# Recurrent layers: one scan over 2048 elements per key channel in place of eight scans over 256

### What is the reference?

```python
# recurrent layer: 4 sequences, 256 steps, 32 heads of 8 key channels x 8 value channels
def step(s, rkvw):
    r_t, k_t, v_t, w_t = rkvw
    a = k_t[:, :, :, None] * v_t[:, :, None, :]
    out = jnp.einsum('bhk,bhkd->bhd', r_t, u * a + s)
    return (a + w_t[:, :, :, None] * s, out)
_, outs = jax.lax.scan(step, s0, xs)
...
# L1: keys and values of the audio context
a = _layer_norm(audio_kv, ln_gamma, ln_beta)
K = (a @ Wk.T).reshape(B, Ta, HEADS, HEAD_DIM).transpose(0, 2, 1, 3)
V = (a @ Wv.T).reshape(B, Ta, HEADS, HEAD_DIM).transpose(0, 2, 1, 3)
```

### What does the change do?

The 8 value channels are laid end to end, and one scan of 2048 elements runs over them. The state starts anew at each multiple of 256: there the factor is zero and the added term is the initial state. The other products are shifted by one element. For this ScalarE writes, for each key channel, the 8 initial states into the product tile AK and a copy of the decay row, repeated 8 times, into a new tile WREP (scan_inputs); WREP has one buffer and shares its place with one of the X5 tiles. For channels 1 to 7 this waits for the scan of the channel before. The audio values move to TensorE's step 0 and the audio keys to its step 1, and ScalarE takes them out in its steps 1 and 2. In li = 0 the 16 key parts are spread as 0, 0, 3, 3, 3, 3, 2, 2 over the steps, not two per step, and the sum of the coefficients moves to step 2.

```diff
+KEYS_A = 16
+KEY_STEPS = ((0, 0, 3, 3, 3, 3, 2, 2), (2,) * 8)
+COEF_AT = (2, 1)
...
-        RK, T1, GB = fm(4), fm(3), fm(3)
+        RK, T1, GB = fm(4), fm(4), fm(3)
         AK = fm(1)
         MK = [fm(8), fm(0)]
-        SS = AR[:, 5 * 2048:5 * 2048 + 2056].rearrange("p (d t) -> p d t", d=S)
+        SS = fm(5)
+        WREP = fm(3)
...
+        def key_parts(li, k):
+            first = KEYS_A * li + sum(KEY_STEPS[li][:k])
+            return range(first, first + KEY_STEPS[li][k])
...  TensorE
-                    pe.wait_ge(g_ready, 4)
-                    for pair in range(4):
-                        audio_values(pair)
-                    for q in range(4):
-                        audio_keys(q)
 
                 for n, k in enumerate((0, 1, 2, 3, 4, 5, "bonus", 6, 7)):
...
+                    if li == 0 and n == 0:
+                        pe.wait_ge(at_ready, 4)
...
                     if k == 0:
                         pe.wait_ge(g_ready, 4 * (li + 1))
                         if li == 0:
-                            pe.wait_ge(k1_out, 4)
-                    if k != "bonus":
-                        for f in range(PER_STEP):
-                            key_part(KEYS_A * li + PER_STEP * k + f)
-                    if k == 1:
+                            for pair in range(4):
+                                audio_values(pair)
+                    if li == 0 and k == 1:
+                        for q in range(4):
+                            audio_keys(q)
+                    if li == 0 and k == 2:
+                        pe.wait_ge(k1_out, 4)
+                    if k == COEF_AT[li]:
                         pe.wait_ge(coef_rk, li + 1)
...
+                    if k != "bonus":
+                        for n_ in key_parts(li, k):
+                            key_part(n_)
...  ScalarE (after the last of its tanh rows, gate_th)
-                def first_state(k):
-                    nc.scalar.copy(SS[:, :, 0], S0[:, S * k:S * k + S]).then_inc(state0, 1)
+                def scan_inputs(k):
+                    if k == 0:
+                        act.wait_ge(mix_scaled, 20 * (li + 1))
+                        act.wait_ge(x5_ready, 20 * (li + 1))
+                        act.wait_ge(moved["w"], 128 * (li + 1))
+                    else:
+                        act.wait_ge(scanned, 8 * li + k)
+                    nc.scalar.copy(AK[:, :, 0], S0[:, S * k:S * k + S]).then_inc(scan_in, 1)
+                    nc.scalar.copy(WREP[:, :, 1:T], WS[:, k, 0:T - 1].unsqueeze(1).to_broadcast([P, S, T - 1])
+                                   ).then_inc(scan_in, 1)
+
+                nc.scalar.activation(WREP[:, :, 0], EPSC[:, 0:1].to_broadcast([P, S]), ACT.Copy, scale=0.0)
+                scan_inputs(0)
                 if li == 0:
                     context_rows()
...
-                first_state(0)
                 for k in range(S):
                     nc.scalar.activation(RK[:, k, :], RS[:, k, :], ACT.Copy,
                                          scale=VEC[:, li, UCOL + k:UCOL + k + 1]).then_inc(coef_ru, 1)
-                if li == 0:
-                    for pair in range(4):
-                        audio_values(pair)
-                    for q in range(4):
-                        audio_keys(q)
-                else:
+                scan_inputs(1)
+                if li == 1:
                     bias_rows(0, 3)
                 for k in range(1, S):
-                    act.wait_ge(read_out, 8 * li + k)
-                    first_state(k)
+                    if k + 1 < S:
+                        scan_inputs(k + 1)
+                    if li == 0 and k == 1:
+                        for pair in range(4):
+                            audio_values(pair)
+                    if li == 0 and k == 2:
+                        for q in range(4):
+                            audio_keys(q)
                     if k == 3:
                         act.wait_ge(coef_sum, li + 1)
                         nc.scalar.copy(CF[:, :], banks[4][:, 0:T]).then_inc(coef_ready, 1)
-                    for f in range(PER_STEP):
-                        key_out(KEYS_A * li + PER_STEP * (k - 1) + f)
+                    keys_out(k - 1)
...  VectorE
                 def scan(k):
-                    for d in range(S):
-                        nc.vector.tensor_tensor_scan(SS[:, d, 1:T + 1], WS[:, k, :], AK[:, d, :],
-                                                     S0[:, S * k + d:S * k + d + 1], ALU.mult,
-                                                     ALU.add).then_inc(scanned, 1)
+                    dve.wait_ge(scan_in, 2 * (8 * li + k + 1))
+                    nc.vector.tensor_tensor_scan(slot(5), slot(3), slot(1), EPSC[:, 0:1], ALU.mult,
+                                                 ALU.add).then_inc(scanned, 1)
...
                 def outer(k):
-                    nc.vector.tensor_tensor(AK, VS, KS[:, k, :].unsqueeze(1).to_broadcast([P, S, T]),
+                    nc.vector.tensor_tensor(AK[:, :, 1:T], VS[:, :, 0:T - 1],
+                                            KS[:, k, 0:T - 1].unsqueeze(1).to_broadcast([P, S, T - 1]),
                                             ALU.mult).then_inc(outer_dve, 1)
...
                 def readout(k):
-                    dve.wait_ge(scanned, 64 * li + 8 * (k + 1))
-                    dve.wait_ge(state0, 8 * li + k + 1)
+                    dve.wait_ge(scanned, 8 * li + k + 1)
...
-                    nc.vector.tensor_tensor(MK[k % 2], SS[:, :, 0:T],
+                    nc.vector.tensor_tensor(MK[k % 2], SS,
                                             RS[:, k, :].unsqueeze(1).to_broadcast([P, S, T]),
                                             ALU.mult).then_inc(read_out, 1)
```

More of the change, by code:

```diff
@@ L43 @@
 QUARTERS = (0, 2, 1, 3)
-PER_STEP = 2
-KEYS_A = PER_STEP * S
+KEYS_A = 16
+KEY_STEPS = ((0, 0, 3, 3, 3, 3, 2, 2), (2,) * 8)
+COEF_AT = (2, 1)
 def build_program(nc, x_in, ctx_in, mask_in, prev_in, s0_in, const_in, wrk_in, vec_in, veca_in,
@@ L215, in build_program @@
         moved = {n: sem(f"moved_{n}") for n in ("w", "k", "v", "r", "a0", "a1")}
-        coef_ru, coef_rk, coef_sum, coef_ready, bonus_ready, state0, outer_dve, scanned, read_out, summed = (
-            sem(n) for n in ("coef_ru", "coef_rk", "coef_sum", "coef_ready", "bonus_ready", "state0", "outer_dve",
+        coef_ru, coef_rk, coef_sum, coef_ready, bonus_ready, scan_in, outer_dve, scanned, read_out, summed = (
+            sem(n) for n in ("coef_ru", "coef_rk", "coef_sum", "coef_ready", "bonus_ready", "scan_in", "outer_dve",
                              "scanned", "read_out", "summed"))
@@ L1084, in rwkv, with keys_out @@
                     take(q, TH, ACT.Tanh, scale=0.5).then_inc(gate_th, 1)
-                def first_state(k):
-                    nc.scalar.copy(SS[:, :, 0], S0[:, S * k:S * k + S]).then_inc(state0, 1)
+                def scan_inputs(k):
[8 more added lines that the diff above has]
+                                   ).then_inc(scan_in, 1)
+                def keys_out(k):
+                    for n in key_parts(li, k):
+                        key_out(n)
+                nc.scalar.activation(WREP[:, :, 0], EPSC[:, 0:1].to_broadcast([P, S]), ACT.Copy, scale=0.0)
+                scan_inputs(0)
                 if li == 0:
@@ L1109, in rwkv @@
                         nc.scalar.copy(CF[:, :], banks[4][:, 0:T]).then_inc(coef_ready, 1)
-                    for f in range(PER_STEP):
-                        key_out(KEYS_A * li + PER_STEP * (k - 1) + f)
-                for f in range(PER_STEP):
-                    key_out(KEYS_A * li + PER_STEP * (S - 1) + f)
+                    keys_out(k - 1)
+                keys_out(S - 1)
                 for q in range(2):
@@ L1469, in rwkv @@
                 outer(0)
-                dve.wait_ge(moved["w"], 128 * (li + 1))
                 for k in range(S):
```

### Where does the old version spend its time?

How to read it: one execution, slowest core, us unless ns; L and a number is a source line. 1 busy time by engine, 2 the same in 40 slices (tenths; PEclk the granted TensorE clock), 3 DMA queues, 4 the chain that set the end, 5 groups by cost and what they waited for, 6 DMA issues and landing times.

```text
span 1238.9 us, 21056 instructions
## 1 busy us (share of the span) xinstructions
PE 1125.4 (91%) x6736; PEld 857.6 (69%) x6736; DVE 919.2 (74%) x1974; ACT 652.3 (53%) x1616; POOL 335.2 (27%) x438
## 2 busy tenths in 40 slices
PE   6979778977778987998899999999899999999988
PEld 3445335645544433356799999997799999999868
DVE  6467956467765289938799999998688887788962
ACT  3433124365552321143677777776666666666762
POOL 2420000000003410001355555553234343344600
PEclk9989998999998999999899999999999999999999
DMA  6580120200002881123122222210010110020001
GB/s 219 62 109 34 52 79 6 92 20 1 2 1 77 92 171 51 52 51 111 41 69 67 68 68 64 67 51 27 13 36 22 34 34 21 25 66 7 6 1 34
DMA packets 45695, 65.10 MB, mean 53 GB/s; under 512 B 8258, under 2 KB 32324, under 8 KB 44996
## 3 DMA queue, kind: packets, MB, share of 16 engines
q1 hardware_dynamic: 45636, 64.34, 20.7%
HBM read 44.40 MB, written 9.44 MB: 43 GB/s over the span
## 4 chain that ended last, share of the span: by engine, by line
PE 51%; DVE 8%; ACT 2%; issue 1%; POOL 1%; SPq 0%; DMA 0%; DVEq 0%; ACTq 0%
PE bank L827 14%; PE bank L829 14%; PE bank L828 14%; PE bank L897 4%; DVE AR L1447 3%; PE bank L550 2%; DVE AR L1465 1%; PE bank L868 1%; PE bank L305 1%; POOL P L1884 0%; DVE XNT L281 0%; SPq L448 0%; DVE PB L1690 0%; PE bank L675 0%; PE bank L596 0%
## 5 line engine op out<-in xcount | busy, mean ns | idle before, releaser
L1884 POOL TENSOR_TENSOR P<-P,RI 128x257 f32<-128x257 f32 x256 | 151.6, 614 | 262.8 <-DVE RI L1684 262.3
L1249 ACT ACTIVATE P<-bank,NM 128x257 f32<-128x257 f32 x256 | 119.2, 472 | 92.3 <-DVE NM L1673 89.9
L1821 POOL TENSOR_TENSOR AR<-AR 128x512 f32<-128x512 f32 x8 | 8.1, 1038 | 400.7 <-ACT AR L1038 400.7
L539 PE MATMUL bank<-AR,WRK 128*128 128x512 f32 x208 | 98.2, 628 | 3.0 <-ACT AR L1077 2.8
L1673 DVE TENSOR_REDUCE NM<-bank 128x1 f32<-128x257 f32 x256 | 96.8, 415 | 4.5 <-PE bank L829 1.6
L1678 DVE TENSOR_TENSOR PT3l<-bank,PT3h 128x512 fp32r<-128x512 f32 x128 | 86.3, 674 | 10.2 <-ACT PT3h L1239 10.1
L675 PE MATMUL bank<-AR,CONST 128*128 128x512 f32 x144 | 70.9, 641 | 21.4 <-DVE AR L1465 21.3
L1239 ACT CAST PT3h<-bank 128x512 fp32r<-128x512 f32 x128 | 75.9, 593 | 26.0 <-PE bank L897 25.1
L1666 DVE TENSOR_TENSOR X<-bank,X 128x512 f32<-128x512 f32 x128 | 86.7, 677 | 1.6 <-PE bank L868 1.5
L1447 DVE TENSOR_TENSOR_SCAN AR<-AR,S 128x256 f32<-128x256 f32 x128 | 84.0, 729 | 2.0 <-DVE AR L1465 0.5
L1167 ACT ACTIVATE P<-P,NM 128x256 f32<-128x256 f32 x128 | 57.1, 501 | 45.4 <-DVE NM L1579 45.4
(11 more groups left out here) (208 smaller groups left out, 3368.6 us busy)
## 6 DMA issues: line engine op xcount, KB each, us to landing
AR<-AR SPq DMA_DIRECT2D x80, 128.0 KB, 6.9
keys<-AR SPq DMA_DIRECT2D x32, 256.0 KB, 2.0
WQK<-in_w SPq DMA_DIRECT2D x32, 256.0 KB, 2.6
KV<-keys SPq DMA_DIRECT2D x16, 512.0 KB, 3.3
KV<-in_w SPq DMA_DIRECT2D x2, 2048.0 KB, 8.0
WV<-in_wv SPq DMA_DIRECT2D x16, 256.0 KB, 2.6
WO<-in_w SPq DMA_DIRECT2D x32, 128.0 KB, 2.0
WRK<-in_wrk SPq DMA_DIRECT2D x1, 3200.0 KB, 12.3
```

The source lines that it names most:

```text
L539: last = nc.tensor.matmul(banks[bank][:, :], w[:, col + stride * c + P * m:col + stride * c + P * m + P], rhs[:, 4 * c + 2 * hf:4 * c + 2 ...
L1249: nc.scalar.activation(P3[:, s % 2, tt, 0:T + 1], banks[tt][:, 0:T + 1], ACT.Exp, bias=NM3[:, s % 2, tt:tt + 1], accum_out=RS3[:, s % 2, t ...
L1884: nc.gpsimd.tensor_tensor(P3[:, s % 2, tt, 0:T + 1], P3[:, s % 2, tt, 0:T + 1], RI3[:, s % 2, tt:tt + 1].to_broadcast([P, T + 1]), ALU.mul ...
```

### How long did it take before?

| | before |
|---|---|
| median of 3 runs | 1238.98 us (1235.89 to 1240.16) |
| profiled execution, its own time | 1240.7 us |
| its span | 1238.9 us |
| TensorE busy | 1125.4 us (91%) |
| VectorE busy | 919.2 us (74%) |
| ScalarE busy | 652.3 us (53%) |
| VectorE busy, 74 to 184 us (the recurrence of li = 0) | 87.87 us of 110.00 |
| VectorE busy, 430 to 536 us (the recurrence of li = 1) | 88.38 us of 106.00 |
| the 128 scans of 256 elements, all | 84.0 us, 729 ns mean |

### What was expected?

VectorE was taken to set the pace in both recurrences. li = 0: 6.4 + 8.6 - 5.2 = 9.8 us gained, less about 1; li = 1: 6.4 - 6.4 = 0; about 9 us in all, 1230 us, range 1218 to 1239.

### What happened to the run time?

New time over old: 0.9973, so close to no change.

The changed kernel takes 1234.7 us (median of 13 runs, 1230.94 to 1235.12) against 1237.81 us (13 runs, 1235.28 to 1240.16) for the kernel before, run beside it. The ratio is 0.9973, 95% interval [0.9962, 0.9984]: about 3.3 us faster. 1230 us had been predicted.

What follows compares the result with a forecast made beforehand.

Steps and rivals of the forecast that it cites:

- The saving is 0.8 us per key channel: VectorE's scans, both recurrences: one scan of 2048 takes about 4.45 us against 5.25 for eight, 12.8 us over 16 channels.
- The first scans wait for ScalarE's row behind the tanh rows, 5.2 and 6.4 us: Start of both recurrences: first scans need ScalarE's repeated row, so start near 83.0 and 446.9 us, 5.2 and 6.4 later.
- The wait of 8.64 us behind the audio copies goes: li = 0, VectorE's second readout: most of its 8.64 us idle time behind ScalarE should go once audio work is spread.
- the first sentence: Both recurrences: VectorE sets the pace with scan, outer product and readout back to back; TensorE and ScalarE follow; no size.
- 9.8 less 1: li = 0: 6.4 + 8.6 - 5.2 = 9.8 us gained, less about 1 us where audio keys hold up ScalarE.
- no change had been forecast: li = 1: 6.4 us saved by the scans less 6.4 us of later first scan, 0.
- ScalarE falls behind, and scans wait for their rows: Steps 2 to 7 of li = 0: ScalarE about 2 us behind in each, 12 us lost, 1242 us; slower: chance 0.10.

### Why the prediction had the direction and not the size

The main cause: the gain comes from the new order of the audio work, and the single scan takes part of it back. With the audio order alone, and eight scans as before, the kernel took 0.9939 of its time before (7.5 us less); with the single scan alone 1.0009; with both, as in the change, 0.9973 (3.3 us less). The forecast gave 0.70 to a gain of over 0.3% and 0.20 to less; it came to 0.27%.

- "The saving is 0.8 us per key channel" was right. One scan of 2048 elements takes 4.48 us, eight of 256 took 5.25: 0.77 us saved, 12.3 us over 16 channels. There was some luck in it: the forecast took about 0.1 us for a start from four operations of 512 elements (2.47 us) beside one of 2048 (2.29 us), which give 0.06 us; the scans themselves give 0.77/7 = 0.11 us. The scan is bound by its elements: 4.48 us are 2.19 ns per element, while the outer product of 2040 elements takes 2.28 us, 1.12 ns per element.
- "The first scans wait for ScalarE's row behind the tanh rows, 5.2 and 6.4 us" was right in kind and nearly in size, though the row itself took 1.89 us and not 2.4: VectorE waits 5.04 and 5.96 us. That gives 11.0 of the 12.3 us back. In the second recurrent layer nothing is left: 90.27 us before, 91.03 after. With this row written ahead of the tanh rows, into a tile that is free by then, and all else as in the change, both waits went, the two recurrences became 4.90 and 5.69 us shorter than in the change, and the kernel took 0.9861 of the time before. So it is the late first row, and not the single scan as such, that takes the gain back.
- "The wait of 8.64 us behind the audio copies goes" was right, and it is the audio order that removes it. With the single scan and the old order it came back as a wait of 8.82 us in front of the third scan.
- The step that failed is the first sentence: VectorE sets the pace in both recurrences, and TensorE follows. That was so before, when TensorE later waited up to 4.95 us for a readout. It is not so after the change, in li = 0. There TensorE lets the gap ahead of the first readout go by (12.60 us idle), and then has sums, audio values, audio keys, coefficient sum and key parts to do: 76.1 us with 1.40 us of idle time. VectorE finished 9.90 us sooner, counted from its first outer product, where 9.8 less 1 had been forecast, and then waited 10.14 us for the last sum where it had waited 3.79. These 6.35 us, which the forecast put at nothing, are the miss. Beside them li = 1 became 0.76 us longer where no change had been forecast, because VectorE's wait for the last sum grew there too (3.79 to 4.96 us), and the 1.1 us by which VectorE did better than forecast go the other way: 8.8 us forecast for the two recurrences, 2.79 in the trace.
- Why the two parts don't add up: once TensorE is the limit, the end hangs on when its first sum starts. With the audio order alone this was at 89.10 us and the copy of the sums followed 76.45 us later; in the change it was at 93.62 us and the copy followed 76.13 us later. The single scan saves time on VectorE, which no longer counts there, and costs time ahead of the first sum, which does. Even with its row in time the single scan is worth only 1.08 us in the first recurrence (90.18 against 91.26 us with the audio order alone), but 4.95 us in the second (85.34 against 90.29), where TensorE still waits for readouts. Leaving out half of the audio products, 6.9 us of TensorE's work with VectorE's and ScalarE's unchanged, took the kernel from 0.9973 to 0.9948 of the time before, 3.1 us; of the rest, 3.05 us turned into waits of TensorE for readouts, and the key parts behind them kept TensorE busy almost without a gap.
- "ScalarE falls behind, and scans wait for their rows" was named as the way to a slower kernel. It didn't happen: behind the first scans the longest wait of a scan for ScalarE's row was 0.27 us.

### What carries over to other kernels?

When work is moved from ahead of a loop into its steps, add up the busy time of every engine from the first step to the last, not only of the one that set the pace before: the engine that takes the moved work may become the limit, and then the start of its first step counts and savings elsewhere don't. A longer instruction that needs a prepared operand can lose its saving per step to a first operand that is late, as 11.0 of 12.3 us here; look at what stands ahead of it in the order of the engine that prepares it. Where one change has two parts, run each alone: here one part was worth more than both.

### What was not expected of the hardware?

ScalarE's copy of 2040 elements takes 1.89 us, 0.93 ns per element; 2.4 us had been scaled up from eight pieces of 256, which carry a start each. The Trainium skill (ScalarE: Activation LUTs, What ACT_TABLE_LOAD costs) gives 186 ns and 0.833 ns per element for an activation with immediate scale and bias, by which 2040 elements would take an estimated 1.89 us; this trace agrees.

That the single scan's saving is only the starts fits a rule of the Trainium skill (DVE: opcode table, instruction layouts, handler registers and perf-mode slots, section 6, Datapath and trigger behaviour): the built-in scan "runs at half throughput". This trace agrees, with 2.19 ns per element beside the outer product's 1.12.

TensorE's first sum behind its long wait is slow: 5.70 us in the changed kernel where later ones take 3.60. The windows of the changed kernel (busy us of PE, PEld, DVE, ACT, POOL, then granted clock, DMA share, GB/s):

```profile
81.00:93.60 12.60, 0.02 (x1) 0.00 (x0) 11.45 (x7) 8.63 (x15) 1.84 (x2) 0.62 0.25 75
93.60:96.00 2.40, 2.38 (x3) 1.18 (x4) 2.35 (x1) 0.00 (x0) 0.00 (x0) 0.50 0.00 0
96.00:99.20 3.20, 3.20 (x7) 1.28 (x6) 3.17 (x2) 1.03 (x2) 0.00 (x0) 0.74 0.03 5
99.20:120.00 20.80, 20.76 (x65) 11.93 (x63) 20.55 (x8) 8.99 (x17) 0.00 (x0) 1.00 0.00 0
```

The granted clock averaged 0.62 while TensorE idled, stood at 0.50 (1.2 GHz) for the first 2.4 us of the sum, and was back at 1.00 (2.4 GHz) from 99.2 us on. Here this cost 2.1 us (5.70 - 3.60) on the engine that is the limit from there on. Not every gap has this price: in li = 1 of the kernel before, a sum behind 2.31 us of idle time took 5.40 us at a granted clock of 0.68, and the next one, behind 3.27 us, took 3.70 us at 1.00. The kernel before paid the like in its audio values, which took 9.01 us behind a gap and 7.07 in the changed kernel; so this cost is not one that the change adds.
